# Residual tiles of the collecting pass: products kept in DRAM instead of a second gather

## The chip, the cores and the metric

The kernel runs on one core of one Trainium2 chip. The metric is the device time of one execution in microseconds (us); shown is the median of several runs, and beside it one execution that the hardware profiler recorded.

## What is computed

Two graph layers with a residual and a layer norm behind each. Only the second layer matters here. It has 6,250 nodes with 128 features (float32), 100,000 edges sorted by `dst`, and one row of 128 edge features for each edge:

```
rij = r[src] * e ;  rji = r[dst] * e
out = segment_sum(rij, dst) + segment_sum(rji, src)
x   = layernorm(x + out)
```

## The kernel before

Edges are cut into 784 tiles of 128, and the tiles into 49 groups of 16 (G = 16). Nodes form 49 blocks of 128. A tile adds its rows into the block of its first edge: a one-hot matrix (edge to lane of the block) is multiplied with the rows on PE, and DVE adds the 128x128 result into an accumulator in SBUF. Edges of a tile that belong to the next block would be lost so; for them there are 48 residual steps, one for each border of two blocks, made of the tile that holds the border once more with the next block's lanes. They form 3 more groups (RGROUPS), 52 in all (ALLG). Groups 49 to 51 are these residual groups; which tile each step takes is read at run time from a small table in SBUF (`ttab` for the order by `dst`, `ttabS` for the order by `src`; one word holds two tile numbers).

The pass at issue is `phase_collect` (L1699), the last but one. Ahead of it a scatter pass has written rji, ordered by `src`, to DRAM (`rows_by_src`, 144 numbers a row). The collecting pass works on both sums at once. For each group:

- SP loads edge features into `ea_c` (2 buffers) and rows by source into `srow` (3 buffers), for groups 0 to 48 in two halves of 512 KB and 576 KB (L1487, L1749), for the residual groups in 16 DMAs of one tile each with the number read from the table (L1740, L1753). The loop is at L1757: ea of group g waits until the multiplies of group g-2 are done, srow of group g+1 until the source sums of g-2 are.
- POOL gathers x1[src] for each of the 16 tiles by one indirect DMA into `got_rows` (2 buffers, L1775), for residual groups with indices `srcR`. From group 2 on each quad of 4 tiles waits until PE has summed the same quad of group g-2.
- DVE multiplies `got_rows` by `ea_c` in place, a quad at a time (L1844), makes the lanes of the next group by source (`source_lanes`, L1807, behind the first quad's sums) and the one-hots by destination (`hot`, L1820), and adds the sums of the quad before (L1834, eight adds of 128x128 in a quad, four for each accumulator).
- ACT makes the one-hots by source of a group from its lanes: for each quad four Abs and one Relu over them (L1787, L1791).
- PE sums (L1869): for each quad the four tiles by destination, then the four by source, and the next quad in the same order. A quad `n` waits for the adds of quad n-3.

All of these are orders written out in the program; nothing is chosen at run time. Instructions wait for semaphores in the order of their engine's queue. Behind the pass, `phase_norm2` adds the two accumulators, normalises the rows and stores them.

Of the kernel before, what the change touches and what calls it, by code (L numbers as in the profile page):

```python
# [27 lines left out]
ALU = mybir.AluOpType  # L28
# [3 lines left out]
P = 128  # L32
# [3 lines left out]
HEADS, HDIM, FEAT, EDIM = 8, 16, 128, 16  # L36
CHUNKS = P // HEADS
GROUPS = -(-E_REAL // (CHUNKS * P))
EDGES = GROUPS * CHUNKS * P
TILES = EDGES // P  # L40
DG = 8
# [89 lines left out]
def group_of(a, g, spread=False, j=None):  # L131


    n = FULL_EDGES
    if isinstance(g, int) and (g * DG if j is not None else g) >= FULL:
        return a[n:].rearrange("(c p) -> c p", p=P) if spread else a[n:].rearrange("(c p) f -> p c f", p=P)
    if j is None:
        d, j = g // DG, g % DG
    else:
        d = g  # L140
    kind = dict(c=CHUNKS, j=DG, p=P)
    if spread:
        v = a[0:n].rearrange("(d c j p) -> d j c p", **kind)
        one = "a b c p -> (a b c) p"
    else:
        v = a[0:n].rearrange("(d c j p) f -> d j p c f", **kind)
        one = "a b p c f -> (a b p) c f"
    if isinstance(d, int):
        return v[d, j]
    return v[bass.ds(d, 1), bass.ds(j, 1)].rearrange(one)  # L150


def windows(nc, engine, table, g, q):
# [1545 lines left out]
def phase_collect(nc, m):  # L1699
    with ExitStack() as ctx:  # L1700
# [8 lines left out]
        idx_ready, link_sem, O_ready, nrel_ready, abs_done, OS_ready, fwd_ready = (  # L1709
            sem(n) for n in ("c_idx", "c_link", "c_O", "c_nrel", "c_abs", "c_OS", "c_fwd"))  # L1710
        tot_d, tot_s, added_d, added_s = (sem(n) for n in ("tot_d", "tot_s", "added_d", "added_s"))
        bank = m.bank
        C = m.const
        got = [[m.got[2 * QUADS + QUADS * k + q] for q in range(QUADS)] for k in range(2)]
        GOT0 = 0
        iota_bank = bank[6][:, 0:P]
        iota = C[:, C_IOTA:C_IOTA + P]

        def parts(g):

            return 2 if g < GROUPS else G

        def landed(engine, sems, g):

            n = len(sems)
            engine.wait_ge(sems[g % n], sum(16 * parts(h) for h in range(g % n, g + 1, n)))

        with nc.Block() as block:
            @block.sync
            def _(sp):  # L1730
                def load_ea(edges, g):
                    k = g % 2
                    if g >= 2:
                        sp.wait_ge(fwd_ready, QUADS * (g - 1))
                    if g < GROUPS:
                        load_group(nc, sp, m, g, k, [(edges.ea, ea[:, k, :, :])], ea_in[k])
                        return
                    for s in range(0, G, 2):
                        for u, tile in enumerate(tiles_of_step(nc, sp, m.ttab, (g - GROUPS) * G + s)):
                            sp.dma_start(ea[:, k, s + u, :], tile_rows(edges.ea, tile)).then_inc(ea_in[k], 16)  # L1740

                def load_sorted(g):
                    k = g % 3
                    if g >= 3:
                        sp.wait_ge(tot_s, QUADS * (g - 2))
                    if g < GROUPS:
                        v = m.S[G * P * g:G * P * (g + 1), :].rearrange("(s p) f -> p s f", p=P)
                        for cs in (slice(0, G // 2), slice(G // 2, G)):
                            sp.dma_start(srow[:, k, cs, :], v[:, cs, :]).then_inc(s_in[k], 16)  # L1749
                        return  # L1750
                    for s in range(0, G, 2):
                        for u, tile in enumerate(tiles_of_step(nc, sp, m.ttabS, (g - GROUPS) * G + s)):
                            sp.dma_start(srow[:, k, s + u, :], tile_rows(m.S[0:EDGES, :], tile)).then_inc(s_in[k], 16)  # L1753

                def every(edges):
                    load_sorted(0)
                    for g in range(ALLG):  # L1757
                        load_ea(edges, g)
                        if g + 1 < ALLG:
                            load_sorted(g + 1)  # L1760

                from_edges(sp, m, every)

            @block.gpsimd
            def _(pool):
                pool.wait_ge(idx_ready, 1)
                pool.wait_ge(m.x1_out, 32)
                for g in range(ALLG):
                    k = g % 2
                    for q in range(QUADS):  # L1770
                        if g >= 2:
                            pool.wait_ge(tot_d, QUADS * (g - 2) + q + 1)
                        for s in range(QUAD * q, QUAD * (q + 1)):
                            at = idx[:, G * g + s:G * g + s + 1] if g < GROUPS else m.srcR[:, G * (g - GROUPS) + s:G * (g - GROUPS) + s + 1]
                            nc.gpsimd.indirect_dma_start(got_rows[:, k, s, :], None, m.X1, bass.IndirectOffsetOnAxis(ap=at, axis=0)).then_inc(got[k][q], 16)  # L1775

            @block.scalar
            def _(act):
                for g in range(ALLG):
                    k = g % 2  # L1780
                    act.wait_ge(nrel_ready, g + 1)
                    for q in range(QUADS):
                        n = QUADS * g + q
                        if g >= 2:
                            act.wait_ge(tot_s, n - 2 * QUADS + 1)
                        for s in range(QUAD * q, QUAD * (q + 1)):
                            last = nc.scalar.activation(OS[:, k, s, :], iota, ACT.Abs, bias=nrel[:, k, s:s + 1])  # L1787
                        last.then_inc(abs_done, 1)
                        act.wait_ge(abs_done, n + 1)
                        here = OS[:, k, QUAD * q:QUAD * (q + 1), :]  # L1790
                        nc.scalar.activation(here, here, ACT.Relu, bias=1.0, scale=-1.0).then_inc(OS_ready, 1)  # L1791

            @block.vector
            def _(dve):
# [7 lines left out]
                def source_lanes(g):  # L1802

                    if g >= 2:
                        dve.wait_ge(OS_ready, QUADS * (g - 1))
                    landed(dve, s_in, g)
                    v.tensor_tensor(nrel[:, g % 2, :], m.baseS[:, G * g:G * (g + 1)], srow[:, g % 3, :, FEAT], ALU.subtract).then_inc(nrel_ready, 1)  # L1807

                def hot(g):

# [11 lines left out]
                def sums(n):  # L1822

                    g, q = n // QUADS, n % QUADS
                    into = windows(nc, dve, m.wtab, g, q)
                    intoS = windows(nc, dve, m.wtabS, g, q)
                    dve.wait_ge(tot_d, n + 1)
                    dve.wait_ge(tot_s, n + 1)
                    for u in range(QUAD):
                        for acc, b, part, done in ((m.acc1, into[u], bank[n % 3], added_d), (m.acc2, intoS[u], bank[3 + n % 3], added_s)):  # L1830
                            if n or u:
                                dve.wait_ge(done, QUAD * n + u)
                            a = acc[:, bass.ds(b, 1), :].rearrange("p b f -> p (b f)")
                            v.tensor_tensor(a, a, part[:, u * P:(u + 1) * P], ALU.add).then_inc(done, 1)  # L1834
# [2 lines left out]
                hot(0)  # L1837
                for g in range(ALLG):
                    k = g % 2
                    landed(dve, ea_in, g)  # L1840
                    for q in range(QUADS):
                        dve.wait_ge(got[k][q], GOT0 + 16 * QUAD * (g // 2 + 1))
                        part = got_rows[:, k, QUAD * q:QUAD * (q + 1), :]
                        v.tensor_tensor(part, part, ea[:, k, QUAD * q:QUAD * (q + 1), :], ALU.mult).then_inc(fwd_ready, 1)  # L1844
                        if g or q:
                            sums(QUADS * g + q - 1)
                        if g + 1 < ALLG and q == 1:
                            source_lanes(g + 1)
                        if g + 1 < ALLG and q == 2:
                            hot(g + 1)  # L1850
# [3 lines left out]
            def _(pe):  # L1854
                for n in range(QUADS * ALLG):
                    g, q, k = n // QUADS, n % QUADS, n // QUADS % 2
                    for side in range(2):
                        if side == 0:
                            if q == 0:
                                pe.wait_ge(O_ready, g + 1)  # L1860
                            pe.wait_ge(fwd_ready, n + 1)
                        else:
                            pe.wait_ge(OS_ready, n + 1)
                        if n >= 3:
# [8 lines left out]
def gnn(nc, x, src, dst, ea, ea16, W_node, W_edge, attn, const, out):  # L1873
# [9 lines left out]
    m.hist = dram("hist_d", (TROWS, 1))  # L1883
    m.H, m.X1 = dram("h_rows", (NODES, HW)), dram("x1_rows", (NODES, FEAT))
    m.Hs, m.meta = dram("h_of_src", (EDGES, FEAT)), dram("edge_rows", (EDGES, MW))
    m.S = dram("rows_by_src", (SROWS, SW))
    m.pos_d = nc.dram_tensor("places", (EDGES,), F32, kind="Internal").ap()
    m.tips, m.carries = dram("tips_d", (P, 2)), dram("carries_d", (P, 2))
    with ExitStack() as ctx:
# [1 line left out]
        m.bank = [ctx.enter_context(nc.psum_tensor(f"bank{n}", [P, 512], F32)) for n in range(8)]  # L1891
        m.begun = ctx.enter_context(nc.semaphore("begun"))

        m.got = [ctx.enter_context(nc.semaphore(f"got{s}")) for s in range(G)]
        m.x1_out = ctx.enter_context(nc.semaphore("x1_out"))
        m.norm = [ctx.enter_context(nc.semaphore(n)) for n in ("n_link", "var_ready", "dev_ready", "low_ready", "by_dve", "by_act")]
        m.const = sb("const", [P, C_WIDTH])
# [58 lines left out]
```

## Time and profile before

| what | value |
|---|---|
| runs | 3947.49 us median of 3 (3944.99 to 3947.66) |
| the profiled execution's own time | 3947.54 us |
| its span, first to last instruction | 3945.8 us |
| POOL busy over the span | 2394.5 us (61%) |
| DVE busy | 2057.4 us (52%) |
| PE busy (matmuls) | 1825.5 us (46%) |
| ACT busy | 662.9 us (17%) |
| moved by DMA | 539.88 MB |

The busy time counts what an engine executes, not what its queue waits for or issues, so SP has none. The shares are averages over passes with different limits. The collecting pass begins at 2823.44 us of the span.

### The profile page before, as it was taken

Reading aid. Unit: us, or ns where it says so; the run is one execution under the profiler, and the core shown is the slowest. Engines: PE = TensorE matmul, PEld = TensorE weight load, DVE = VectorE, ACT = ScalarE, POOL = GpSimd, SP = SyncE. Lnnn points to the kernel's source line nnn. Section 1 sums busy time; section 2 is a strip of 40 time slices with the busy share of each in tenths; the row PEclk is TensorE's granted clock in tenths of the full one; section 3 lists DMA queues with packets and bytes.
Section 4 is the critical chain, followed back from the end, with each engine's and each line's share of the span. In section 5 each row is a group of like instructions: output and inputs, shape, how many; then the busy total and the mean of one; then the engine's idle time right before and its main releaser. Section 6 shows DMA issues by size and latency. Waiting matters only on the chain. (4 is left out here: it accounts for less than half of the span.)

```text
span 3945.8 us, 50240 instructions
## 1 busy us (share of the span) xinstructions
PE 1825.5 (46%) x9909; PEld 1673.3 (42%) x9910; DVE 2057.4 (52%) x4826; ACT 662.9 (17%) x1899; POOL 2394.5 (61%) x2454
## 2 busy tenths in 40 slices
PE   4134656565656563121333333333265565555662
PEld 3034556555555553121333332232255555555552
DVE  4534767676767664721222222222366666666666
ACT  0001111111111110200000000000133333333332
POOL 0775757574746000062777777777777777777773
PEclk8556666666666666565666666666677867777676
DMA  3458595959595511254667866876455565556653
GB/s 88 117 116 160 129 159 126 153 132 155 132 153 131 70 41 37 71 131 87 165 165 164 172 156 163 164 163 147 141 158 161 163 165 161 153 159 166 165 145 88
DMA packets 984277, 539.88 MB, mean 137 GB/s; under 512 B 278836, under 2 KB 943694, under 8 KB 984014
## 3 DMA queue, kind: packets, MB, share of 16 engines
q1 hardware_dynamic: 801826, 313.68, 39.3%
q0 software_dynamic: 78336, 170.62, 15.6%
q10 hardware_dynamic: 103852, 52.75, 5.1%
q8 instruction: 83, 1.36, 0.1%
q14 instruction: 180, 1.47, 0.1%
HBM read 406.64 MB, written 130.17 MB: 136 GB/s over the span
## 5 line engine op out<-in xcount | busy, mean ns | idle before, releaser
L824 POOL DMA_INDIRECT rows<-h_rows,idx x784 | 774.2, 988 | 404.2 <-issue 283.4
L1590 POOL DMA_INDIRECT rows_by_src<-cross,idx_s x784 | 759.2, 968 | 334.9 <-issue 229.2
L1775 POOL DMA_INDIRECT got_rows<-x_rows,idx_c x784 | 766.9, 978 | 244.7 <-issue 235.6
L1689 PE MATMUL bank<-acc_odd,OT_s 128*128 x1664 | 370.9, 390 | 747.7 <-issue 648.7
L1689 PEld LDWEIGHTS bank<-acc_odd,OT_s 128*128 128x128 f32 x1664 | 319.9, 273 | 798.8 <-issue 792.3
L1869 PE MATMUL bank<-got_rows,O_c 128*128 128x128 f32 x1664 | 351.0, 377 | 495.8 <-DVE got_rows L1844 473.7
L1834 DVE TENSOR_TENSOR acc<-acc,bank 128x128 f32 x1664 | 463.3, 287 | 178.5 <-issue 114.7
L1869 PEld LDWEIGHTS bank<-got_rows,O_c 128*128 128x128 f32 x1664 | 305.3, 275 | 536.3 <-DVE got_rows L1844 465.1
L1666 DVE TENSOR_TENSOR cross<-ea_s,bank 128x512 f32<-128x512 f32 x208 | 143.0, 688 | 561.8 <-DMA rows_by_src<-cross,idx_s 324.5
L1185 PE MATMUL bank<-const,O_b 128*128 128x128 f32 x832 | 186.9, 367 | 493.8 <-DVE O_b L1117 493.8
L1787 ACT ACTIVATE OS_c<-const,nrel_c 128x128 f32<-128x128 f32 x832 | 263.3, 387 | 716.2 <-DVE nrel_c L1807 706.2
L1185 PEld LDWEIGHTS bank<-const,O_b 128*128 128x128 f32 x832 | 140.7, 193 | 507.9 <-DVE O_b L1117 504.6
L1208 PE MATMUL bank<-msg_b,O_b 128*128 128x136 f32 x1664 | 320.7, 350 | 22.9 <-DVE acc_odd L1154 9.0
L1869 PE MATMUL bank<-srow,OS_c 128*128 128x128 f32 x1664 | 312.9, 351 | 0.0
L1869 PEld LDWEIGHTS bank<-srow,OS_c 128*128 128x128 f32 x1664 | 297.3, 267 | 0.0
L1208 PEld LDWEIGHTS bank<-msg_b,O_b 128*128 128x128 f32 x1664 | 280.9, 246 | 35.5 <-DVE msg_b L753 10.5
L1661 DVE TENSOR_TENSOR OT_s<-dstR,bank 128x2048 f32<-128x2048 int32 x52 | 118.9, 2287 | 295.1 <-DMA ea_s<-in_ea 295.0
L1154 DVE TENSOR_TENSOR acc<-acc,bank 128x136 f32 x416 | 123.2, 296 | 273.9 <-PE bank L1208 257.0
L1195 PEld LDWEIGHTS bank<-sdst,OT_b 128*128 128x128 f32 x1664 | 259.6, 228 | 9.1 <-issue 3.3
L1195 PE MATMUL bank<-sdst,OT_b 128*128 x1664 | 257.7, 275 | 1.8 <-issue 0.9
L1579 POOL IOTA aside<- 128x800 uint32 x1 | 0.9, 868 | 390.6 <-POOLq L1345 390.6
L1844 DVE TENSOR_TENSOR got_rows<-got_rows,ea_c 128x512 f32<-128x512 f32 x208 | 143.1, 688 | 169.6 <-DMA got_rows<-x_rows,idx_c 156.1
(281 smaller groups left out, 2020.5 us busy)
## 6 DMA issues: line engine op xcount, KB each, us to landing
srow<-rows_by_src SPq DMA_DIRECT2D x98, 576.0 KB
h_of_src<-rows ACTq DMA_DIRECT2D x49, 1024.0 KB
h_b<-h_of_src SPq DMA_DIRECT2D x98, 512.0 KB
dstR<-in_dst SPq DMA_DIRECT2D x98, 512.0 KB, 14.4
ea_s<-in_ea SPq DMA_DIRECT2D x98, 512.0 KB, 17.7
ea_c<-in_ea SPq DMA_DIRECT2D x98, 512.0 KB
rows<-h_rows,idx POOLq DMA_INDIRECT x784
rows_by_src<-cross,idx_s POOLq DMA_INDIRECT x784
```

What stands on the lines that cost most here:

```text
L824: nc.gpsimd.indirect_dma_start(rows[:, b.k, s, :], None, m.H, bass.IndirectOffsetOnAxis(ap=idx[b.k][:, s:s + 1], axis=0)).then_inc(rows_in ...
L1185: last = nc.tensor.transpose(bank[q % 2][:, u * P:(u + 1) * P], O[:, b.k, QUAD * q + u, :], ident)
L1195: last = nc.tensor.matmul(bank[2][:, s * W:(s + 1) * W], OT[:, q % 2, u, :], m.sdst[:, bass.ds(blocks[u], 1), 0:W].rearrange("p b h -> p ( ...
L1208: nc.tensor.matmul(slot(u), O[:, k, s, :], msg[:, k, s, :], start=True, stop=True).then_inc(agg_psum[u], 1)
L1590: nc.gpsimd.indirect_dma_start(m.S, bass.IndirectOffsetOnAxis(ap=at, axis=0), cross[:, k, s, :], None).then_inc(put[k][q], 16)
L1666: v.tensor_tensor(cross[:, k, QUAD * q:QUAD * (q + 1), 0:FEAT], quad_of(ea[:, k, :, :], q), as_quad(bank[q]), ALU.mult).then_inc(back_read ...
L1689: last = nc.tensor.matmul(bank[q][:, u * P:(u + 1) * P], OT[:, k, QUAD * q + u, :], m.x1[:, bass.ds(blocks[u], 1), :].rearrange("p b f -> ...
L1775: nc.gpsimd.indirect_dma_start(got_rows[:, k, s, :], None, m.X1, bass.IndirectOffsetOnAxis(ap=at, axis=0)).then_inc(got[k][q], 16)
L1787: last = nc.scalar.activation(OS[:, k, s, :], iota, ACT.Abs, bias=nrel[:, k, s:s + 1])
L1834: v.tensor_tensor(a, a, part[:, u * P:(u + 1) * P], ALU.add).then_inc(done, 1)
L1844: v.tensor_tensor(part, part, ea[:, k, QUAD * q:QUAD * (q + 1), :], ALU.mult).then_inc(fwd_ready, 1)
L1869: last = nc.tensor.matmul(bank[3 * side + n % 3][:, u * P:(u + 1) * P], one_hot[:, s, :], rows[:, s, 0:FEAT], start=True, stop=True)
```

## The change

Each group's products (`got_rows` after the multiply) are stored to a DRAM tensor `products`, laid out as [group, partition, tile of the group, feature], by two DMAs that SP issues (`keep`). Group 48, which doesn't belong to a whole domain of 8 groups, is stored as eight part groups of two tiles, so that a tile's place can be worked out from its number. POOL gathers 49 groups only, and from group 2 on waits for the store of g-2 too. For a residual group g, `load_kept` brings the 16 tiles back from `products` into `got_rows`: SP loads those of even place, ACT those of odd place, 8 DMAs each, with the tile number from `ttab` and the place in `products` worked out in registers. It waits until the sums of group g-2 are done, and for group 49 until all stores have landed. Residual groups have no ea load and no multiply. In the order by source the three residual groups come first: group g takes the sorted group 49 + g for g under 3, and g - 3 from there on. Semaphores `got0` to `got7` are shared with the scatter pass now, so the first count there is set by `GOT0`. The core of the diff (the waits on DVE's and PE's side of the loaded tiles follow from it):

```
+def place_of(nc, engine, tile):
+    within = lambda x, n: nc.s_assert_within(engine.snap(x), 0, n - 1, ...)
+    return within(((tile >> 7) << 3) + (tile & (DG - 1)), FULL + DG), within((tile >> 3) & (G - 1), G)
+
+def rows_at(a, place):
+    g, c = place
+    return a[bass.ds(g, 1), :, bass.ds(c, 1), :].rearrange("a p b f -> (a p b) f")
+
+def kept_half(a, g, half):
+    if g < FULL:
+        return a[g][:, half * G // 2:(half + 1) * G // 2, :].rearrange("p c f -> p (c f)")
+    return a[g:g + DG].rearrange("j p c f -> p c j f")[:, half, :, :]
...
+        def sorted_group(g):
+            return g + GROUPS if g < RGROUPS else g - RGROUPS
...
+        def load_kept(engine, g, u):
+            engine.wait_ge(tot_d, QUADS * (g - 1))
+            if g == GROUPS:
+                for h in range(2):
+                    engine.wait_ge(kept[h], 32 * ((GROUPS + 1 - h) // 2))
+            for s in range(0, G, 2):
+                tile = tiles_of_step(nc, engine, m.ttab, (g - GROUPS) * G + s)[u]
+                engine.dma_start(got_rows[:, g % 2, s + u, :], rows_at(m.products, place_of(nc, engine, tile))).then_inc(back[g - GROUPS], 16)
...
             @block.sync
+                def keep(g):
+                    sp.wait_ge(fwd_ready, QUADS * (g + 1))
+                    for half in range(2):
+                        cs = slice(half * G // 2, (half + 1) * G // 2)
+                        sp.dma_start(kept_half(m.products, g, half), half_shape(got_rows[:, g % 2, cs, :], g)).then_inc(kept[g % 2], 16)
...
                 def every(edges):
                     load_sorted(0)
                     for g in range(ALLG):
-                        load_ea(edges, g)
+                        if g < GROUPS:
+                            load_ea(edges, g)
+                        if 2 <= g < GROUPS + 2:
+                            keep(g - 2)
                         if g + 1 < ALLG:
                             load_sorted(g + 1)
+                        if g == GROUPS + 1:
+                            load_kept(sp, GROUPS, 0)
+                        if g >= GROUPS + 1:
+                            load_kept(sp, g, 0)
...
             @block.gpsimd
-                for g in range(ALLG):
+                for g in range(GROUPS):
                     for q in range(QUADS):
                         if g >= 2:
                             pool.wait_ge(tot_d, QUADS * (g - 2) + q + 1)
+                            pool.wait_ge(kept[k], 32 * (g // 2))
...
             @block.scalar
                 for g in range(ALLG):
                     k = g % 2
+                    if g > GROUPS:
+                        load_kept(act, g - 1, 1)
                     act.wait_ge(nrel_ready, g + 1)
...
+                load_kept(act, ALLG - 1, 1)
...
             @block.tensor
-                            pe.wait_ge(fwd_ready, n + 1)
+                            if g < GROUPS:
+                                pe.wait_ge(fwd_ready, n + 1)
+                            elif q == 0:
+                                pe.wait_ge(back[g - GROUPS], 16 * G)
```

## Rows read from the trace of the kernel before

**Rows 1.** The page's costliest groups: busy and mean ns, then idle before and its releaser.

```profile
L1775 POOL DMA_INDIRECT got_rows<-x_rows,idx_c x784 | 766.9, 978 | 244.7 <-issue 235.6
```

**Rows 2.** Waits from 2900 to 3850 us: us in total, times, longest.

```profile
POOL got_rows L1775 <- PE bank L1869: 3.1, 10, 0.3
```

**Rows 3.** Timeline around group 23: start us, us, engine, line; queue entries are marked q.

```profile
3297.12 1.31 POOL L1775 DMA_INDIRECT got_rows<-x_rows,idx_c  x1 [0.30 <-issue]
...
3303.02 0.68 DVE L1844 TENSOR_TENSOR got_rows<-got_rows,ea_c 128x512 f32<-128x512 f32 x1
...
3303.73 0.99 SPq L1487 DMA_DIRECT2D ea_c<-in_ea  x2
...
3317.66 1.36 POOL L1775 DMA_INDIRECT got_rows<-x_rows,idx_c  x1 [0.30 <-issue]
3319.32 0.94 POOL L1775 DMA_INDIRECT got_rows<-x_rows,idx_c  x1 [0.30 <-issue]
...
3323.60 0.68 DVE L1844 TENSOR_TENSOR got_rows<-got_rows,ea_c 128x512 f32<-128x512 f32 x1
```

**Rows 4.** Windows of one period: stretch, us, busy by engine, granted clock, DMA share, GB/s.

```profile
3306.00:3310.00 4.00, 3.24 (x18) 2.78 (x17) 2.79 (x9) 0.00 (x0) 3.03 (x3) 0.68 1.15 313
...
3314.00:3324.00 10.00, 7.54 (x32) 6.95 (x32) 7.86 (x21) 6.27 (x18) 7.87 (x8) 0.59 0.23 58
```

**Rows 5.** DMA issues from 1655 to 1672 us: count, KB each, us to landing.

```profile
x_rows<-acc_odd SPq DMA_DIRECT2D x1, 1600.0 KB, 9.7
x_rows<-acc_odd SPq DMA_DIRECT2D x1, 1536.0 KB, 7.0
```

**Rows 6.** DMA view of the scatter pass, 1800 to 2600 us.

```profile
q1 hardware_dynamic: 168245, 83.47, 55.8%
...
ea_s<-in_ea SPq DMA_DIRECT2D x80, 512.0 KB, 17.7
```

**Rows 7.** DMA issues from 1483 to 1566 us, residual tiles of the attention pass.

```profile
h_b<-h_of_src SPq DMA_DIRECT2D x48, 64.0 KB, 1.8
```

**Rows 8.** Timeline of the beginning of the collecting pass.

```profile
2823.44 4.11 POOL L1775 DMA_INDIRECT got_rows<-x_rows,idx_c  x1 [6.03 <-DVE idx_c L1796]
2825.63 1.02 SPq L1749 DMA_DIRECT2D srow<-rows_by_src  x2
...
2829.56 3.93 SPq L1749 DMA_DIRECT2D srow<-rows_by_src  x2
...
2836.16 0.69 DVE L1844 TENSOR_TENSOR got_rows<-got_rows,ea_c 128x512 f32<-128x512 f32 x1 [0.29 <-DMA got_rows<-x_rows,idx_c]
...
2836.99 2.05 PE L1869 MATMUL bank<-got_rows,O_c 128*128 128x128 f32 x8 [46.76 <-DVE got_rows L1844]
...
2838.83 1.91 PE L1869 MATMUL bank<-srow,OS_c 128*128 128x128 f32 x8
...
2867.70 0.94 POOL L1775 DMA_INDIRECT got_rows<-x_rows,idx_c  x1 [0.30 <-issue]
```

**Rows 9.** Timeline of the end of the pass.

```profile
3798.92 13.75 SPq L1753 DMA_DIRECT2D srow<-rows_by_src  x16
...
3824.58 1.28 ACT L1787 ACTIVATE OS_c<-const,nrel_c 128x128 f32<-128x128 f32 x4 [11.25 <-DVE nrel_c L1807]
...
3828.00 0.94 POOL L1775 DMA_INDIRECT got_rows<-x_rows,idx_c  x1 [0.31 <-issue]
...
3831.38 0.63 ACT L1791 ACTIVATE OS_c<-OS_c 128x512 f32<-128x512 f32 x1
...
3906.96 2.35 DVE L1834 TENSOR_TENSOR acc<-acc,bank 128x128 f32 x8 [1.27 <-issue]
```

**Rows 10.** Timeline of SP's queue, single-tile loads of one residual pair and the next.

```profile
3813.71 0.34 SPq L1740 DMA_DIRECT2D ea_c<-in_ea  x1
...
3814.38 0.34 SPq L1740 DMA_DIRECT2D ea_c<-in_ea  x1
...
3815.51 0.34 SPq L1740 DMA_DIRECT2D ea_c<-in_ea  x1
```

More of the change, by code:

```diff
@@ L150, in group_of, with half_shape @@
     return v[bass.ds(d, 1), bass.ds(j, 1)].rearrange(one)
+def place_of(nc, engine, tile):
+    within = lambda x, n: nc.s_assert_within(engine.snap(x), 0, n - 1, skip_runtime_bounds_check_because="each is a part of a tile's number")
+    return within(((tile >> 7) << 3) + (tile & (DG - 1)), FULL + DG), within((tile >> 3) & (G - 1), G)
[6 more added lines that the diff above has]
+    return a[g:g + DG].rearrange("j p c f -> p c j f")[:, half, :, :]
+def half_shape(a, g):
+    return a.rearrange("p c f -> p (c f)") if g < FULL else a
 def windows(nc, engine, table, g, q):
@@ L1711, in phase_collect, with landed @@
         tot_d, tot_s, added_d, added_s = (sem(n) for n in ("tot_d", "tot_s", "added_d", "added_s"))
+        kept = [sem(f"kept{k}") for k in range(2)]
+        back = [sem(f"kept_back{r}") for r in range(RGROUPS)]
         bank = m.bank
         C = m.const
-        got = [[m.got[2 * QUADS + QUADS * k + q] for q in range(QUADS)] for k in range(2)]
-        GOT0 = 0
+        got = [[m.got[QUADS * k + q] for q in range(QUADS)] for k in range(2)]
+        GOT0 = 16 * QUAD * (ALLG // 2)
         iota_bank = bank[6][:, 0:P]
         iota = C[:, C_IOTA:C_IOTA + P]
-        def parts(g):
-            return 2 if g < GROUPS else G
-        def landed(engine, sems, g):
+        def sorted_group(g):
+            return g + GROUPS if g < RGROUPS else g - RGROUPS
+        def landed(engine, sems, g, residual=0):
             n = len(sems)
-            engine.wait_ge(sems[g % n], sum(16 * parts(h) for h in range(g % n, g + 1, n)))
+            engine.wait_ge(sems[g % n], sum(16 * (G if h < residual else 2) for h in range(g % n, g + 1, n)))
+        def load_kept(engine, g, u):
[6 more added lines that the diff above has]
+                engine.dma_start(got_rows[:, g % 2, s + u, :], rows_at(m.products, place_of(nc, engine, tile))).then_inc(back[g - GROUPS], 16)
         with nc.Block() as block:
@@ L1734, in load_ea @@
                         sp.wait_ge(fwd_ready, QUADS * (g - 1))
[L1735 to L1740, printed above, removed]
+                    load_group(nc, sp, m, g, k, [(edges.ea, ea[:, k, :, :])], ea_in[k])
+                def keep(g):
[3 more added lines that the diff above has]
+                        sp.dma_start(kept_half(m.products, g, half), half_shape(got_rows[:, g % 2, cs, :], g)).then_inc(kept[g % 2], 16)
                 def load_sorted(g):
@@ L1745, in load_sorted @@
                         sp.wait_ge(tot_s, QUADS * (g - 2))
-                    if g < GROUPS:
-                        v = m.S[G * P * g:G * P * (g + 1), :].rearrange("(s p) f -> p s f", p=P)
+                    sg = sorted_group(g)
+                    if sg < GROUPS:
+                        v = m.S[G * P * sg:G * P * (sg + 1), :].rearrange("(s p) f -> p s f", p=P)
                         for cs in (slice(0, G // 2), slice(G // 2, G)):
@@ L1751, in load_sorted @@
                     for s in range(0, G, 2):
-                        for u, tile in enumerate(tiles_of_step(nc, sp, m.ttabS, (g - GROUPS) * G + s)):
+                        for u, tile in enumerate(tiles_of_step(nc, sp, m.ttabS, (sg - GROUPS) * G + s)):
                             sp.dma_start(srow[:, k, s + u, :], tile_rows(m.S[0:EDGES, :], tile)).then_inc(s_in[k], 16)
@@ L1772, in _ @@
                             pool.wait_ge(tot_d, QUADS * (g - 2) + q + 1)
+                            pool.wait_ge(kept[k], 32 * (g // 2))
                         for s in range(QUAD * q, QUAD * (q + 1)):
-                            at = idx[:, G * g + s:G * g + s + 1] if g < GROUPS else m.srcR[:, G * (g - GROUPS) + s:G * (g - GROUPS) + s + 1]
+                            at = idx[:, G * g + s:G * g + s + 1]
                             nc.gpsimd.indirect_dma_start(got_rows[:, k, s, :], None, m.X1, bass.IndirectOffsetOnAxis(ap=at, axis=0)).then_inc(got[k][q], 16)
@@ L1805, in source_lanes @@
                         dve.wait_ge(OS_ready, QUADS * (g - 1))
-                    landed(dve, s_in, g)
-                    v.tensor_tensor(nrel[:, g % 2, :], m.baseS[:, G * g:G * (g + 1)], srow[:, g % 3, :, FEAT], ALU.subtract).then_inc(nrel_ready, 1)
+                    landed(dve, s_in, g, RGROUPS)
+                    sg = sorted_group(g)
+                    v.tensor_tensor(nrel[:, g % 2, :], m.baseS[:, G * sg:G * (sg + 1)], srow[:, g % 3, :, FEAT], ALU.subtract).then_inc(nrel_ready, 1)
                 def hot(g):
@@ L1825, in sums @@
                     into = windows(nc, dve, m.wtab, g, q)
-                    intoS = windows(nc, dve, m.wtabS, g, q)
+                    intoS = windows(nc, dve, m.wtabS, sorted_group(g), q)
                     dve.wait_ge(tot_d, n + 1)
@@ L1839, in _ @@
                     k = g % 2
-                    landed(dve, ea_in, g)
+                    if g < GROUPS:
+                        landed(dve, ea_in, g)
                     for q in range(QUADS):
-                        dve.wait_ge(got[k][q], GOT0 + 16 * QUAD * (g // 2 + 1))
-                        part = got_rows[:, k, QUAD * q:QUAD * (q + 1), :]
-                        v.tensor_tensor(part, part, ea[:, k, QUAD * q:QUAD * (q + 1), :], ALU.mult).then_inc(fwd_ready, 1)
+                        if g < GROUPS:
+                            dve.wait_ge(got[k][q], GOT0 + 16 * QUAD * (g // 2 + 1))
+                            part = got_rows[:, k, QUAD * q:QUAD * (q + 1), :]
+                            v.tensor_tensor(part, part, ea[:, k, QUAD * q:QUAD * (q + 1), :], ALU.mult).then_inc(fwd_ready, 1)
                         if g or q:
@@ L1860, in _ @@
                                 pe.wait_ge(O_ready, g + 1)
-                            pe.wait_ge(fwd_ready, n + 1)
+                            if g < GROUPS:
+                                pe.wait_ge(fwd_ready, n + 1)
+                            elif q == 0:
+                                pe.wait_ge(back[g - GROUPS], 16 * G)
                         else:
@@ L1885, in gnn @@
     m.Hs, m.meta = dram("h_of_src", (EDGES, FEAT)), dram("edge_rows", (EDGES, MW))
+    m.products = dram("products", (FULL + DG, P, G, FEAT))
     m.S = dram("rows_by_src", (SROWS, SW))
@@ L1892, in gnn @@
         m.begun = ctx.enter_context(nc.semaphore("begun"))
-        m.got = [ctx.enter_context(nc.semaphore(f"got{s}")) for s in range(G)]
+        m.got = [ctx.enter_context(nc.semaphore(f"got{s}")) for s in range(2 * QUADS)]
         m.x1_out = ctx.enter_context(nc.semaphore("x1_out"))
```

## The prediction

> **What bounds the kernel now.** I read the page's costliest groups first. In the collecting pass the gathers on POOL are the longest row: 784 of them busy 766.9 us, idle 244.7 us, nearly all of it "issue", the 0.30 us that stands before each even when nobody is waited for [rows 1]. The waits of the pass come next: from 2900 to 3850 us POOL waits for the rest of the kernel 3.1 us in all [rows 2]. So until the last group of real edges POOL sets the pace alone. The timeline shows the period: 16 gathers from 3298.73 (0.30 after the last gather of group 22, 3297.12 + 1.31) to the end of the 16th at 3317.66 + 1.36 = 3319.02, about 20.6 us with the gap; the group's last multiply ends at 3303.70 for group 22, at 3324.28 for group 23, 5.3 us after the last gather [rows 3]. The pass begins at 2823.44; group 48, the last one of real edges, has its last gather until 3828.00 + 0.94 = 3828.94; the last sum ends at 3906.96 + 2.35 = 3909.31 [rows 8, 9]. Everything behind that sum (36.5 us of the span) is untouched. In the residual part the SP queue is the slow one: 16 single-tile loads take it 13.75 us, and that row is one of six, ea and srow for each of three groups [rows 9].
>
> **Steady part: nothing gained, nothing lost.** The change adds one store of 1,024 KB for each of 49 groups and a wait of POOL for it before a buffer is gathered into again. The 32 sums and 4 multiplies of a group stay. Each store is issued on SP behind the next ea load, when the last multiply is done. For group 22 that is 3303.70; SP issues ea at 3303.73 for 0.99 us [rows 3], the store next, about 1 us for its two DMAs. The engines are full from about 3305 to 3314 with ea and srow (share 1.15 in the first row) and at 0.23 afterwards, so there is room [rows 4]. Ea and srow are 2,200 KB in about 9 us, so ea takes 4 to 5; two stores of 1,536 KB and 1,600 KB to DRAM land 7.0 and 9.7 us after issue, the queue moving about 290 KB per us, so 1,024 KB takes 3.6 us and 1.6 us of fixed time [rows 5]. The store lands 1 + 4.9 + 3.6 us after the multiply, 9.5 us in all. POOL needs the buffer at 3319.32, 15.6 us after it [rows 3]. 6 us are to spare, so POOL doesn't wait: cost 0. Behind POOL's waiting gather there are only further gathers, so any excess would be paid in full. SP's next jobs (srow for a group that is 20 us off) bear 1 us of delay. From below, the cost can't be negative: POOL's gathers are issued at the same pace. From above: in the scatter pass, ea queued behind another 1,024 KB lands after 17.7 us [rows 6]; that bound is a rival below.
>
> The Trainium skill (DMA: Bandwidth & Descriptors, Anatomy of one DMA) gives a transfer about 2 us of fixed time, mostly the receipt of the last write, plus its bytes at 436 GB/s. By it the store would take an estimated 4.4 us where the rows above give 5.2, and the sum below would be 0.8 us less.
>
> **The beginning: +14.0 us.** Now the residual tiles by source come first, so sorted loads 0, 1 and 2 are 16 DMAs of one tile each in place of two halves. SP spends 14.6 us on such a row (13.75 to the last issue's end, and the next table word) [rows 9], and it issues in order: srow 0, ea 0, srow 1, ea 1, srow 2, ea 2, store 0. From 2825.63: srow 0 until 2840.3; ea 0 issued until 2841.3, landed 2846.5 (before: first multiply at 2836.16) [rows 8]; srow 1 until 2856.4; ea 1; srow 2 from 2857.8 until 2872.2. The multiplies of group 0 need ea 0, and in their middle the lanes of group 1 need all of srow 1 (2856.4 + 1.8 landing [rows 7]), so the fourth ends near 2865, ahead of SP's 2872.2, which therefore sets the end: ea 2 issued 2872.2, store 0 behind it 2873.2, landed 9.5 us after the former, 2881.7. POOL has gone through groups 0 and 1 alone and would start group 2 at 2867.70 [rows 8]. It waits 14.0 us, and, as it is the bound, the rest of the pass is later by that. Bounds: 5 us, if SP got each row out in half the time; 20, if full queues hold SP up as they did there (3.93 us for two issues). The next stores find SP on time again.
>
> **The gathers removed: -60.6, and what is late instead.** POOL drops the 48 residual gathers. But the last sum didn't follow POOL's end alone; what matters is the stretch from the last gather of group 48 to the last sum, 3909.31 - 3828.94 = 80.4 us before. After, it is a chain:
> - last multiply of group 48, 5.3 us; its store with nothing ahead, 0.5 + 5.2: 11.0 us;
> - `load_kept` for group 49: 8 iterations on SP and 8 on ACT side by side. In the rows a table word with one tile's DMA has a pitch of 3815.51 - 3814.38 = 1.13, a second tile 3814.38 - 3813.71 = 0.67, of which the DMA is 0.34 and the register work 0.33 [rows 10]. An iteration here is 1.13 plus the place (two numbers made of the tile's, with their addresses), which I take as twice 0.33: 1.8 us, 14.4 for eight. No row has it: bounds 1.13 (9.0) and 2.2 (17.6), with 1.8 next to the pitch of a whole pair, 1.80;
> - landing 1.8 us (64 KB tiles in the attention pass) [rows 7]; 27.2 us so far.
>
> What follows makes it slow. ACT's program is: `load_kept` of group 49, one-hots of group 50, `load_kept` of 50, one-hots of 51, `load_kept` of 51. The one-hots of 50 need the lanes that DVE writes only behind the first sums of group 49, so they wait for group 49's rows. Each further group then costs, in series: first quad on PE at the slow clock 2.05 + 1.91 - a little overlap, 3.7 [rows 8]; its eight sums and the lanes, 2.5; one-hots from 3824.58 to 3831.38, 6.9 with the last one's hand-over [rows 9]; 14.4 for ACT's eight DMAs; landing 1.8. That is 29.3 us, twice: 58.6, so 85.8 to the rows of group 51. Its sums: 3.7 for the first quad, 3 x 3.62 (1.27 idle and 2.35 busy is the cadence of the last quads [rows 9]) and 2.35: 17.0 us. Sum 102.8 against 80.4: +22.4 us. The 12 multiplies saved are 0.68 us each, in DVE time that waits anyway.
>
> The Trainium skill (Advanced Engine Details and Errata, Clock Domains) gives the sequencers of SP and ACT the same 1.2 GHz. By it ACT's iteration costs what SP's does, as assumed; no row has ACT in such a loop.
>
> **Sum.** 14.0 + 22.4 = +36.4 us on a span of 3945.8; the profiled execution took 3947.5 with 1.7 us around it, the median of the runs shown within 0.1 of that. Forecast 3984 us. With the iteration from 1.13 to 2.2 (24 of them in series: -16 to +10) and the beginning from 5 to 20 (-9 to +6), unlikely both at an end, its own range is 3966 to 4000.
>
> **Rivals.**
> - *The store lands too late in every period.* With two buffers the period becomes (20.5 + 5.3 + L) / 2 once L, multiply to landing, is over 15.4. For: the 17.7 us of the scatter pass. Against: there SP's queue takes 55.8% of the engines [rows 6], here they are at 0.23 for half of each period [rows 4]. At L = 17.7 the period is 21.75, 1.1 us more for 47 groups: +54, 4038 us.
> - *The end isn't in series: faster.* If the loads of 50 and 51 are issued while sums run (ACT's one-hots out of the chain, 24 iterations one behind another), the end is 11.0 + 24p + 1.8 + 17.0 after the last gather. At p = 1.8 that is 73.0, the change loses 14.0 - 7.4 = 6.6 us (3954); at the lower row, p = 1.13, it gains 50.6 - 27.1 - 14.0 = 9.5 us: 3938. It decides at p = 1.52. For: SP's half is free of ACT, and waits only for group 49's totals. Against: ACT issues half of each group in program order.
> - *The beginning is hidden.* If POOL's wait for store 0 ends by 2868, 14 us go: 3970. Against: 48 single DMAs at 0.9 us are 44 us of SP, from 2825.63. It lies in the range of the forecast.
>
> **How the numbers follow.** Forecast with its hidden-beginning variant 0.78; late store 0.10; parallel end 0.12, of which faster 0.05, within 0.2% 0.04, slower 0.03. 0.2% (7.9 us) is about what a measurement of this kernel can tell from no change. Adding a little for what I have overlooked gives faster 0.06, same 0.06, slower 0.88. The range for 8 in 10 goes from 3954, the parallel end at p = 1.8, to 4012, half-way into the late store.
>
> **What would show it.** Right: POOL's group 2 starts near 2882, waiting for a DMA store of products; from there on groups 20.6 us apart with POOL's waits small again; the last gather ends near 3843; SP and ACT then each show three rows of eight loads of products, ACT's with its one-hots between them, over 14 us long; the last sum ends near 3946. Wrong: POOL waiting for a store in each group (late store); ACT's third row of loads beginning less than 20 us behind its second (the end not in series); a group 2 that starts at 2868.

## The result, and the profile after

The changed kernel takes 3986.87 us (median of 4 runs, 3982.66 to 3991.74) against 3947.57 us before: 1.0101 of it, 95% interval 1.0084 to 1.0119. It is slower by 39 us. The profiled execution's span is 3986.8 us, 41.0 more than before.

The page's group of the gathers, after (busy us and mean ns, then idle before, and its releaser):

```profile
L1821 POOL DMA_INDIRECT got_rows<-x_rows,idx_c x784 | 768.1, 980 | 262.3 <-issue 229.5
```

The same 784 gathers as in [rows 1], busy for the same time; the row of 48 residual gathers is gone. But the idle time is 17.6 us longer, and POOL's timeline shows it in one piece:

```profile
2868.47 0.94 POOL L1821 DMA_INDIRECT got_rows<-x_rows,idx_c  x1 [0.30 <-issue]
2887.35 1.41 POOL L1821 DMA_INDIRECT got_rows<-x_rows,idx_c  x1 [17.94 <-DMA products<-got_rows]
```

This is the end of group 1 and the beginning of group 2; the bracket says that the engine sat idle for 17.94 us and that the landing of a store of products ended it. What made that store late stands in SP's queue (us of start, us, line):

```profile
2829.11 13.68 SPq L1791 DMA_DIRECT2D srow<-rows_by_src  x16
2842.84 1.06 SPq L1510 DMA_DIRECT2D ea_c<-in_ea  x2
2844.72 15.37 SPq L1791 DMA_DIRECT2D srow<-rows_by_src  x16
2860.13 1.05 SPq L1510 DMA_DIRECT2D ea_c<-in_ea  x2
2862.00 14.29 SPq L1791 DMA_DIRECT2D srow<-rows_by_src  x16
2876.34 1.05 SPq L1510 DMA_DIRECT2D ea_c<-in_ea  x2
2877.44 1.76 SPq L1777 DMA_DIRECT2D products<-got_rows  x2
```

48 single-tile loads come ahead of the first store. It is issued at 2877.44 and has landed at 2886.61, 9.2 us later; POOL's gather begins 0.74 us behind the landing.

The end of the pass, in the timeline of PE, DVE and ACT (L1924 sums, L1884 adds, L1835 the Abs of the one-hots, L1761 the loads of products):

```profile
3849.31 1.12 POOL L1821 DMA_INDIRECT got_rows<-x_rows,idx_c  x1 [0.31 <-issue]
...
3862.63 11.85 ACTq L1761 DMA_DIRECT2D got_rows<-products  x8
...
3876.25 2.05 PE L1924 MATMUL bank<-got_rows,O_c 128*128 128x128 f32 x8 [16.43 <-issue]
...
3882.90 0.18 DVE L1857 TENSOR_TENSOR nrel_c<-baseS,srow 128x16 f32<-128x16 f32 x1
3883.11 1.28 ACT L1835 ACTIVATE OS_c<-const,nrel_c 128x128 f32<-128x128 f32 x4 [27.34 <-DVE nrel_c L1857]
...
3891.14 11.79 ACTq L1761 DMA_DIRECT2D got_rows<-products  x8
...
3904.65 2.05 PE L1924 MATMUL bank<-got_rows,O_c 128*128 128x128 f32 x8 [18.33 <-DMA got_rows<-products]
...
3919.19 11.78 ACTq L1761 DMA_DIRECT2D got_rows<-products  x8
...
3932.72 2.04 PE L1924 MATMUL bank<-got_rows,O_c 128*128 128x128 f32 x8 [18.51 <-DMA got_rows<-products]
...
3947.95 2.35 DVE L1884 TENSOR_TENSOR acc<-acc,bank 128x128 f32 x8 [1.26 <-issue]
```

This is one chain: loads on ACT, then PE behind an idle time of 16 to 18 us that their landing ends (the first is marked "issue", but the last of its eight loads lands at 3876.16, 0.09 us ahead of it), the first sums, the lanes (`nrel_c`), the one-hots, and only then ACT's next loads. It repeats every 28 us. SP's own loads of the three groups are one unbroken row, over long before ACT's:

```profile
3862.39 37.03 SPq L1761 DMA_DIRECT2D got_rows<-products  x24
```

By these marks the 41.0 us go to four stretches. The pass begins 2.7 us later (2826.11 against 2823.44), which I don't count as the change's: its start lies between 2803 and 2833 in the twelve profiles of this document. From the first gather to group 2's: 61.24 us against 44.26 [rows 8], +17.0. From there to the end of group 48's last gather (3850.43): 963.08 against 961.24, +1.8. From there to the last sum (3950.30): 99.9 against 80.4 [rows 9], +19.5. From the last sum to the end 36.5 in both.

### The profile page after: what moved, and what is told of

Its sections match the earlier page's. It is cut to its first block and busy times, and to the rows that moved or that the text cites. A ratio compares the mean times of both kernels' runs of the same rounds, so it can differ in the third digit from the quotient of the medians.

```text
span 3986.8 us, 50722 instructions
## 1 busy us (share of the span) xinstructions
PE 1818.8 (46%) x9909; PEld 1670.8 (42%) x9910; DVE 2051.1 (51%) x4814; ACT 662.8 (17%) x1899; POOL 2346.9 (59%) x2406
## 5 line engine op out<-in xcount | busy, mean ns | idle before, releaser
L1924 PE MATMUL bank<-got_rows,O_c 128*128 128x128 f32 x1664 | 341.8, 370 | 546.8 <-DVE got_rows L1896 480.9
L1884 DVE TENSOR_TENSOR acc<-acc,bank 128x128 f32 x1664 | 464.0, 287 | 245.4 <-PE bank L1924 117.6
L1924 PEld LDWEIGHTS bank<-got_rows,O_c 128*128 128x128 f32 x1664 | 298.7, 269 | 583.2 <-DVE got_rows L1896 457.9
L1835 ACT ACTIVATE OS_c<-const,nrel_c 128x128 f32<-128x128 f32 x832 | 263.3, 387 | 749.3 <-DVE nrel_c L1857 720.9
L1924 PE MATMUL bank<-srow,OS_c 128*128 128x128 f32 x1664 | 308.5, 348 | 0.0
L1924 PEld LDWEIGHTS bank<-srow,OS_c 128*128 128x128 f32 x1664 | 292.8, 264 | 0.0
L1896 DVE TENSOR_TENSOR got_rows<-got_rows,ea_c 128x512 f32<-128x512 f32 x196 | 135.0, 689 | 139.8 <-DMA got_rows<-x_rows,idx_c 137.4
```

The costliest lines, as they stand in the source:

```text
L1924: last = nc.tensor.matmul(bank[3 * side + n % 3][:, u * P:(u + 1) * P], one_hot[:, s, :], rows[:, s, 0:FEAT], start=True, stop=True)
```

## The experiments

In each run's trace I read the same three stretches as above: A, from the pass's first gather to group 2's first; B, from there to the end of group 48's last gather; C, from there to the last sum. They don't depend on when the pass begins. The ratio is against the kernel before in the same runs; that kernel alone took 3928.8 us beside e1 to e4, 3948.5 beside a_after_again, e5, e7 and e8, and 3949.0 beside e6 and e9, so ratios count and not times.

| kernel | A | B | C | ratio, 95% interval |
|---|---|---|---|---|
| before | 44.3 | 961.2 | 80.4 | 1 |
| changed | 61.2 | 963.1 | 99.9 | 1.0101 (1.0084 to 1.0119) |
| a_after_again | 59.8 | 959.6 | 100.1 | 1.0105 (1.0083 to 1.0127) |
| e1_order_only | 43.4 | 959.7 | 70.1 | 0.9977 (0.9967 to 0.9986) |
| e2_store_only | 44.0 | 963.6 | 112.3 | 1.0083 (1.0064 to 1.0102) |
| e3_act_ahead | 60.2 | 962.8 | 75.8 | 1.0038 (1.0023 to 1.0053) |
| e4_source_middle | 43.8 | 961.3 | 99.4 | 1.0059 (1.0041 to 1.0078) |
| e5_middle_ahead | 43.9 | 962.5 | 76.2 | 0.9995 (0.9984 to 1.0005) |
| e6_order_middle | 44.0 | 962.5 | 70.0 | 0.9968 (0.9958 to 0.9979) |
| e7_store_twice | 63.1 | 988.2 | 105.3 | 1.0186 (1.0167 to 1.0205) |
| e8_store_thrice | 66.8 | 1069.0 | 109.6 | 1.0413 (1.0389 to 1.0438) |
| e9_one_gathered | 43.9 | 960.5 | 67.5 | 0.9963 (0.9950 to 0.9977) |

### One part of the change alone: the order

`e1_order_only` is the kernel before with

```
+        def sorted_group(g):
+            return g + GROUPS if g < RGROUPS else g - RGROUPS
```

used for the sorted loads, lanes and windows.

> The kernel before with one part of the change: the three residual groups by source come first; the second gather stays, nothing is stored. My theory: the 17 us that POOL loses ahead of group 2 are its wait for store 0, which stands behind 48 single-tile loads in SP's queue. Without the store POOL doesn't wait there, though the first multiplies are as late as in the changed kernel (near 2849 us). The end gets shorter, as SP has only ea to load in it: last sum some 11 us behind the last gather in place of 20, so about 9 us less than before: 3939 us. Rival, that the late first groups alone hold POOL up through its wait for the sums: a gap of 10 us or more ahead of group 2 or 3, and 3950 us or more.

SP's queue is as slow here as in the changed kernel at the beginning (rows of 14.21, 15.06 and 13.69 us for 16 loads each), and still A is 43.4. So it is not the lateness of the first groups that costs, but POOL's wait for a store behind those loads. C falls by 10.3 us, from 80.4 to 70.1, as POOL's own end plus 9.5 us:

```profile
3873.17 0.95 POOL L1780 DMA_INDIRECT got_rows<-x_rows,srcR  x1 [0.30 <-issue]
...
3881.24 2.35 DVE L1840 TENSOR_TENSOR acc<-acc,bank 128x128 f32 x8 [1.27 <-issue]
```

By itself the order is a gain of 0.2%.

### The other part alone: store and load back

`e2_store_only` is the changed kernel with `sorted_group(g)` returning g.

> The changed kernel with the old order by source: residual groups by source last. My theory: the gap of 17.9 us ahead of group 2 is gone. At the end SP has 14.6 us of single-tile loads by source between store 48 and the loads of products, so the rows of group 49 are in about 14 us later, and the rest of the chain follows: 3987 - 17 + 14 = 3984 us. Rival, that the end is bound by ACT alone and SP's part has slack: 3970 us.

A is back at 44.0: the pause at group 2 needs both parts together. C is 112.3, 12.4 more than in the changed kernel, and SP's queue shows the reason; the store of group 48 is issued at 3816.56, then the last row by source, and only then the loads of products:

```profile
3816.56 1.05 SPq L1777 DMA_DIRECT2D products<-got_rows  x2
3820.59 14.22 SPq L1791 DMA_DIRECT2D srow<-rows_by_src  x16
3836.19 36.99 SPq L1761 DMA_DIRECT2D got_rows<-products  x24
```

ACT begins its first eight at 3823.23, 13 us ahead of SP; SP's eight come last and set the end. The rival (SP has slack there) is out.

### The end: is it a series through ACT?

`e3_act_ahead`:

```
             for g in range(ALLG):
                 k = g % 2
-                if g > GROUPS:
-                    load_kept(act, g - 1, 1)
+                if g == GROUPS + 1:
+                    load_kept(act, GROUPS, 1)
+                if g > GROUPS:
+                    load_kept(act, g, 1)
...
-            load_kept(act, ALLG - 1, 1)
```

> The changed kernel; ACT issues its half of group 50's loads ahead of the one-hots of 50, and its half of 51 ahead of the one-hots of 51. Series theory (loads, landing, first sums, lanes, one-hots, next loads): each later group's rows no longer wait for one-hots; rows of 51 in 60 us after the last gather of group 48 in place of 82, the last sum 77 us after it in place of 99.9, so 23 us less than the changed kernel: 3964 us. Rival, that the chip's DMA issue or PE at its slow clock sets the end and ACT's order doesn't: within 5 us of 3987.

C falls from 99.9 to 75.8, with the same loads, the same DMAs and the same sums; 77 was expected. ACT's loads of groups 49 and 50 are one row now, and those of 51 no longer wait for the one-hots of 51; PE waits for products twice, and the second time half as long as in the changed kernel:

```profile
3837.37 24.86 ACTq L1761 DMA_DIRECT2D got_rows<-products  x16
...
3870.36 11.79 ACTq L1761 DMA_DIRECT2D got_rows<-products  x8
```

```profile
3850.96 2.05 PE L1925 MATMUL bank<-got_rows,O_c 128*128 128x128 f32 x8 [16.40 <-issue]
...
3883.86 2.05 PE L1925 MATMUL bank<-got_rows,O_c 128*128 128x128 f32 x8 [8.56 <-DMA got_rows<-products]
```

The first is group 49, the second group 51; group 50's loads are in by the time PE comes to it. So 24 of the 99.9 us were the order of ACT's program.

### The beginning: where SP has time

`e4_source_middle` and `e5_middle_ahead` (this with e3's edit too):

```
-            return g + GROUPS if g < RGROUPS else g - RGROUPS
+            return g if g < 23 else (GROUPS + g - 23 if g < 23 + RGROUPS else g - RGROUPS)
```

> The changed kernel; the residual groups by source come as groups 23 to 25, where SP's queue is idle for most of a period, in place of 0 to 2. My theory: no gap ahead of group 2, and 14.6 us of single-tile loads fit in SP's 20.6 us period, at most 2 us lost there: 3987 - 17 = 3970 us. Rival, that the store of the period is delayed behind those loads: three gaps of POOL of some us near group 25, 3975 to 3985 us.

A is 43.8, B doesn't grow. The single-tile loads fit between two stores:

```profile
3270.23 1.77 SPq L1777 DMA_DIRECT2D products<-got_rows  x2
3274.82 14.19 SPq L1791 DMA_DIRECT2D srow<-rows_by_src  x16
3289.23 1.01 SPq L1510 DMA_DIRECT2D ea_c<-in_ea  x2
3290.29 1.79 SPq L1777 DMA_DIRECT2D products<-got_rows  x2
```

> The changed kernel with both cures: residual groups by source in the middle, and ACT's loads ahead of its one-hots. If the two losses are separate, they add up: no gap ahead of group 2 (-17), 76 us at the end in place of 99.9 (-24): 41 us less than the changed kernel, 0.999 to 1.000 of the kernel before. Rival, that they hide each other (an end that finds the DMA queues fuller): 1.003 or more.

A 43.9 and C 76.2: the two losses are separate and add up. What is left is the kernel before within its interval, 0.9995. C is 4.2 us under the kernel before, but 6.1 over that of the order alone (70.1): even freed of both losses, the store and the load back leave a longer end than the 60.6 us of gathers that they remove.

### The changed kernel again

> The changed kernel itself, unaltered, on the chip of this call, so that the next three have it beside them: 1.010 of the kernel before, a gap of 17 to 18 us ahead of group 2 and 99 to 100 us from the last gather of group 48 to the last sum. A ratio under 1.006 would say that part of the loss belongs to the chip and not to the kernel.

The ratio is the same, A is 1.4 us shorter and C within 0.2. B is 3.5 us shorter than in the first profile: differences of that size in B say nothing.

### The room that the store has in a period

`e7_store_twice` stores the products to one more tensor ahead of `products`, `e8_store_thrice` to two more; all waits count every copy:

```
-    for half in range(2):
+    for copy, half in [(c, h) for c in m.copies + [m.products] for h in range(2)]:
         ...
-        sp.dma_start(kept_half(m.products, g, half), ...
+        sp.dma_start(kept_half(copy, g, half), ...
```

> The changed kernel with each group's products stored twice (to a second tensor first), and the waits count both. It measures the room that the store has in a period. By the trace of the changed kernel a period is 20.6 us, the last multiply ends 7.3 us after the last gather, and the store lands some 9.5 us later, so 4 us are to spare. One more store is 3.6 us: just in, 0 to 20 us more than the changed kernel over 47 groups, and 4 at the end. Rival, that the room is really next to nothing: POOL waits in every group, 3.6 / 2 = 1.8 us a period, 85 us more.

> The changed kernel with each group's products stored three times, the waits count all. Two more stores are 7.2 us, so the store lands 16.7 us after the last multiply: with two buffers the period is (20.5 + 7.3 + 16.7) / 2 = 22.2 us, 1.6 us more in each of 47 groups, 75 us and 7 at the end: 80 us more than the changed kernel, 1.030 of the kernel before, and POOL waiting for a store in nearly every group. Rival, that stores are taken in beside other traffic for nothing: as the changed kernel.

POOL's waits from 2950 to 3800 us, changed kernel, then stored twice, then three times (us in total, times, longest):

```profile
POOL got_rows L1821 <- DMA products<-got_rows: 5.5, 18, 0.3
```

```profile
POOL got_rows L1821 <- DMA products<-got_rows: 30.0, 26, 2.3
```

```profile
POOL got_rows L1821 <- DMA products<-got_rows: 82.4, 29, 5.4
```

In the first, 0.3 is the gap that stands before every gather: POOL has not waited. In B, the second store costs 988.2 - 963.1 = 25 us, both together 106. Neither rival holds (85 us for one, or nothing for two), but both expectations were too low: 0 to 20 and 75 in B. Against the second profile of the changed kernel, taken in the same comparison as these two, it is 28.6 and 109.4.

Over 47 groups the periods are longer by 0.53 and 2.26 us. With two buffers a delay of POOL is half of what the store is late: x - r = 1.07 and 2x - r = 4.51 for a store's time x and the room r, so as an estimate x = 3.4 us and r = 2.4 us (2.2 by the second profile), where the prediction had 3.6 and 6. The two equations are exact only if the room is the same in each period and the store alone is to blame. Neither is quite so: the waits range from nothing to 2.3 us in the first of the two kernels, and in the second 13 us of POOL's extra waiting in B are put down to PE's sums.

The landings in the traces give the room without that. In the changed kernel the store has landed 10.1 us after the last multiply and 3.3 us before POOL begins group g+2 (medians of 47 groups). Wherever POOL does wait for a store, in all three kernels, it begins 0.74 us behind the landing. So the room is 3.3 - 0.74 = 2.6 us. One more store moves the landing from 10.1 to 12.9 us after the last multiply, two to 16.5 (median of the 24 groups whose landing that trace has): 2.8 and 3.6 us for a store. The size of a store was about right; the room was too large. Of the 3.5 us too many, 2.2 are that the last multiply ends later in the period (see the last section), 0.6 the landing (10.1 and not 9.5), and 0.7 the step from the landing to the gather, for which the prediction had nothing.

### The version without the second part, and a mixed one

`e6_order_middle` is the kernel before with the order of e4.

> The kernel before, gathers and all, with the residual groups by source as groups 23 to 25. If moving them out of the end is what helps and where they go is free as long as POOL isn't held up, it equals the run with them in front: 70 us from the last gather of group 48 to the last sum in place of 80.4, 0.9975 of the kernel before. Rival, that the place counts: SP's 14.6 us of issues in three neighbouring periods delay ea, POOL or DVE shows gaps near group 25, and the ratio is 0.999 to 1.000.

C is 70.0, as with the residual groups in front, and the interval overlaps that run's. Front or middle makes no difference.

`e9_one_gathered` is e5 with group 49 gathered and multiplied as before:

```
-                for g in range(GROUPS):
+                for g in range(GROUPS + 1):
...
-                            at = idx[:, G * g + s:G * g + s + 1]
+                            at = idx[:, G * g + s:G * g + s + 1] if g < GROUPS else m.srcR[:, s:s + 1]
...
-            if g == GROUPS:
+            if g == GROUPS + 1:
                 for h in range(2):
                     engine.wait_ge(kept[h], 32 * ((GROUPS + 1 - h) // 2))
```

and group 49's ea loads and multiplies with it, behind the store of group 47.

> A version meant to beat both: residual groups by source in the middle, ACT's loads ahead of the one-hots, and group 49 gathered and multiplied as before (POOL needs no store for it), only 50 and 51 come from the stored products. Of the end's terms the first drops out: POOL ends group 49 at 20 us behind group 48's last gather, group 50's rows are in at 26 while 49 is summed, group 51's wait for 49's sums (30 us), 12 us of issue, 2 of landing, and 17.6 us of sums: 62 us in place of 80.4 before and 99.9 in the changed kernel. 17 us less than before: ratio 0.9955 to 0.997. Rival, that a store or SP's 14.6 us of ea loads for group 49 hold it up: a wait of POOL at group 49 and 0.998 or more.

POOL doesn't wait at group 49 (its 16 gathers end 20.3 us behind group 48's), but C is 67.5 and not 62. ACT's first row of loads begins 16.4 us after group 48's last gather (3838.76), where the changed kernel's begins 12.2 us after it. Store 48 is issued right behind 16 loads of ea and a load by source here, and its two DMAs take 3.64 us to issue in place of 1.01. The first row waits for that store, so by this reading the traffic that the rival named showed at the end and not at POOL; no run isolates it. Behind that row stand the one-hots of group 50, and ACT's last eight loads begin 36.4 us after group 48's last gather, 6.4 us later than expected. PE waits for them:

```profile
3858.74 11.79 ACTq L1761 DMA_DIRECT2D got_rows<-products  x8
...
3872.26 2.04 PE L1928 MATMUL bank<-got_rows,O_c 128*128 128x128 f32 x8 [11.47 <-DMA got_rows<-products]
```

It beats both kernels, 0.9963 of the one before, but not e6 (0.9968) by more than the intervals. Both are some 1.4% faster than the changed kernel; e6 needs neither stores nor a tensor for them, so e6 is the version to keep.

## Why the prediction was right, and where it was not

The prediction was 3984 us, slower by 36; measured 3987, slower by 39. The mechanism of both losses is the one described, but that the number is so near is in part luck: the beginning was 3.0 us longer than predicted, the end 2.9 us shorter, and the two errors cancel. Step by step, for the profiled execution:

- *Steady part, 0.* B is 1.8 us longer in one profile and 1.6 shorter in the other of the same kernel: nothing that can be told. POOL doesn't wait for stores there. The rival "late store" is out, but its threshold was nearer than the prediction said: about 2.6 us of room and not 6.
- *The beginning, +14.0.* Measured +17.0, and +15.5 in the second profile. The mechanism is as described and e2 and e4 remove it. Mis-sized were, first, SP's rows: it started 0.8 us later against POOL's first gather than before, and a row of 16 with ea behind it has a pitch of 15.6 and 17.3 us, with a pause near 0.8 us behind each ea. Store 0 was issued at 2877.44, where the prediction's 2873.2, moved by the 2.7 us, would be 2875.9: 1.5 us. (Taken at its own 14.6 and 1.0 us throughout, its third row would end at 2871.4 and not 2872.2.) Second, what follows the issue: the landing took 9.2 us and not 8.5, and 0.74 us went by from it to the gather, which the sum has at nothing: another 1.4 us. The range of 5 to 20 held it.
- *The end, +22.4.* Measured +19.5. The chain is the one described, link by link: 10.7 us to the landing of store 48 (3861.09; 5.1 of it from its issue, where the prediction had 5.2 from its rows and 4.4 by the estimate beside them), 1.5 to ACT's first DMA, 11.9 for the row, landing 1.8 (last DMA of the first row over at 3874.48, PE at 3876.25), in all 25.8 where the prediction had 27.2; 28.4 and 28.1 us for each further group where it had 29.3, and 17.6 us for the last sums where it had 17.0. The term that was off is the iteration of `load_kept`: 1.8 us taken, 1.64 measured on ACT (11.85 us from the first DMA's start to the last one's end, 0.34 of it the last DMA, over seven pitches) and 1.60 on SP (37.03 us for 24). So the rows are 11.8 us long, and the sign "over 14 us long" didn't show, while the three rows with the one-hots between them did. The Trainium skill (Advanced Engine Details and Errata, Clock Domains) has the two sequencers at one clock; by that rule the loops should cost the same, and within 3% the trace agrees. e3 shows that the links are in series.
- *Rival "the end isn't in series".* Not so in the changed kernel. e3 made it nearly so, and its C of 75.8 answers to the rival's sum at the measured pitch: 11.0 + 24 x 1.64 + 1.8 + 17.0 = 69.2, with one row of one-hots (7 us) left between ACT's loads, 76.
- *Rival "the beginning is hidden".* It isn't: 17.9 us in one gap.
- The 2.7 us by which the pass begins later was no step; it lies within the spread of the changed kernel's runs (9 us).

## What to carry to other kernels

A result kept in DRAM is bought with an order: the reader must wait for the last store, and each reload then costs issue time on a queue, here 1.6 us for a tile of 64 KB, against 1.25 us for POOL's gather of it. Two queues share the reloads, so 16 of them are issued in 13 us where the gathers took 20; what made the end longer is that they waited, for the last store and for one another's sums and one-hots. Removing work from the engine that sets the pace brings nothing at an end where the replacement is a longer series; write the end out link by link for both versions before counting the gain. A load issued from a compute engine's queue inherits everything that stands before it there, and moving it ahead of work that it doesn't need gave back 24 us here; single-tile loads with register work belong where their queue is idle, not ahead of a store that a buffer waits for.

## What the runs showed of the hardware

In the changed kernel the store doesn't hold POOL up, but the rows gathered beside it are used later. The second multiply of a group, which waits for the landing of its rows in nearly all groups, begins 6.2 us after their last gather where it was 4.9 before. The last multiply waits for no landing; it stands behind the work that DVE came to later, and ends 6.3 to 8.3 us after the group's last gather in groups 2 to 47 (median 7.3), where the median was 5.3 before [rows 3]. It goes with the stores and not with the order: 5.5 and 5.3 us in e1 and e6, which store nothing, 7.8 with two stores and 8.6 with three (medians). That the gathers share the 16 DMA engines with the stores is the likely reason, argued and not shown. The windows from 2950 to 3800 us put the DMA share at 0.59 before and 0.71 after (the columns as in [rows 4]):

```profile
2950.00:3800.00 850.00, 494.02 (x2664) 462.42 (x2663) 575.65 (x1625) 305.14 (x836) 647.64 (x665) 0.75 0.59 161
```

```profile
2950.00:3800.00 850.00, 483.82 (x2650) 453.57 (x2651) 576.06 (x1619) 306.01 (x839) 647.71 (x664) 0.74 0.71 211
```

POOL's busy time is equal in both to 0.1 us: 50 GB/s more on the same 16 engines costs the issue of gathers nothing.

The same kernel took 3928.8 us in one comparison and 3948 to 3949 in others, so 0.5% lies between them, more than five of the eleven effects in the table; only kernels timed side by side can be compared.
